# Scans in halves from PSUM without attention, and two copies and a subtraction moved between engines, in a fused Mamba, attention and MoE block

**Profiler page.** One profiled execution on the slowest core, in us unless ns is written; L12 is line 12 of the kernel. 1 busy time (PEld: TensorE's weight loads), 2 busy tenths in 40 slices (PEclk: granted clock), 3 DMA queues, 4 the chain that ended last, 5 costly groups with the idle time before them and its releaser, 6 DMA issues.

```text
span 1507.2 us, 17524 instructions
## 1 busy us (share of the span) xinstructions
PE 1104.8 (73%) x6288; PEld 457.5 (30%) x6388; DVE 1169.3 (78%) x1383; ACT 702.7 (47%) x1298; POOL 513.2 (34%) x272
## 2 busy tenths in 40 slices
PE   1345354677887898779977898788867987896894
PEld 0111111232333333323333333333333333442442
DVE  5099369799678887988798888888899889359345
ACT  0332532236833664446643674376436641560560
POOL 2344454254425433433343433443254331000000
PEclk9665856778997899979997999799989998799796
DMA  1200160030123013211122013301230120020000
GB/s 28 52 11 1 35 127 0 14 77 3 33 61 77 4 33 68 55 26 33 44 53 52 1 33 71 75 3 33 53 77 3 33 53 21 18 59 21 3 15 7
DMA packets 25965, 55.28 MB, mean 37 GB/s; under 512 B 8582, under 2 KB 8970, under 8 KB 23499
## 3 DMA queue, kind: packets, MB, share of 16 engines
q1 hardware_dynamic: 25878, 54.15, 15.7%
HBM read 28.54 MB, written 13.00 MB: 28 GB/s over the span
## 4 chain that ended last, share of the span: by engine, by line
PE 34%; DVE 29%; issue 10%; ACT 4%; POOL 4%; another core or an unknown queue 1%; DMA 0%; DVEq 0%; POOLq 0%; ACTq 0%; SPq 0%
DVE row_max L944 12%; PE ps L1368 7%; DVE state L995 7%; PE ps L1237 5%; PE ps L1353 5%; PE ps L1142 4%; PE ps L1286 3%; POOL read L676 2%; DVE drive L1004 2%; PE ps L1162 2%; ACT probs L819 2%; PE ps L1153 2%; PE ps L1147 2%; PE ps L1337 2%; PE ps L1356 1%
## 5 line engine op out<-in xcount | busy, mean ns | idle before, releaser
L676 POOL TENSOR_TENSOR read<-state,c_rep 128x1024 f32<-128x1024 f32 x128 | 305.3, 2385 | 428.4 <-DVE state L995 424.9
L819 ACT ACTIVATE probs<-ps 128x512 f32<-128x512 f32 (+3 forms) x768 | 326.9, 496 | 116.8 <-PE ps L1356 85.1
L944 DVE TENSOR_REDUCE row_max<-ps 128x1 f32<-128x640 f32 (+7 forms) x352 | 332.8, 986 | 52.3 <-PE ps L1241 50.4
L995 DVE TENSOR_TENSOR_SCAN state<-decay,drive 128x1024 f32<-128x1024 f32 x128 | 351.3, 2744 | 1.8 <-POOL read L676 1.1
L1237 PE MATMUL ps<-k_stack,q_stack 128*128 128x512 bf16 (+3 forms) x672 | 199.3, 375 | 87.6 <-DVE row_max L944 84.2
L780 ACT ACTIVATE decay<-ps,a_scale 128x512 f32<-128x512 f32 x256 | 174.8, 695 | 164.3 <-DVE state L995 91.2
L1004 DVE TENSOR_TENSOR drive<-ps,b_rep 128x512 f32<-128x512 f32 x256 | 170.9, 678 | 88.6 <-PE ps L1286 88.0
L1353 PE MATMUL ps<-q_stack,k_stack 128*128 128x512 bf16 (+3 forms) x727 | 201.7, 344 | 26.3 <-DMA q_stack<-max_parts_dram 17.8
L1286 PE MATMUL ps<-dt_rows,pick 128*128 128x512 bf16 x229 | 106.3, 464 | 94.4 <-DVE drive L1004 68.1
L1368 PE MATMUL ps<-probs,v_aug 128*32 128x512 f32 (+3 forms) x1536 | 172.2, 522 | 4.4 <-ACT acc_sb L808 1.7
L1353 PEld LDWEIGHTS ps<-q_stack,k_stack 128*128 128x128 bf16 x768 | 76.3, 102 | 225.3 <-ACT probs L819 92.5
(11 more groups left out here) (178 smaller groups left out, 1256.9 us busy)
## 6 DMA issues: line engine op xcount, KB each, us to landing
q_stack<-q_parts_dram SPq DMA_DIRECT2D x48, 192.0 KB
k_stack<-k_parts_dram SPq DMA_DIRECT2D x48, 192.0 KB
dt_rows<-read SPq DMA_DIRECT2D x96, 64.0 KB, 2.0
u_rows<-read SPq DMA_DIRECT2D x96, 64.0 KB, 2.0
k_parts_dram<-read SPq DMA_DIRECT2D x40, 128.0 KB, 2.4
q_parts_dram<-read SPq DMA_DIRECT2D x24, 128.0 KB, 2.2
xs<-in_x SPq DMA_DIRECT2D x8, 256.0 KB, 3.7
residual<-in_x SPq DMA_DIRECT2D x8, 256.0 KB, 9.3
```

The costliest lines, as they stand in the source:

```text
L676: pool.tensor_tensor(read[:, k % (2 * NG), :], state[:, k % 2, :], c_rep[:, :], ALU.mult)\
L819: act.activation(probs[:, e % (2 * QUAD), 0:w], bank_of(("scores", e))[:, 0:w], ACT.Exp, scale=SCALE).then_inc(exped.sem, 1)
L944: dve.tensor_reduce(row_max[:, i, h0:h0 + nh], scores[:, :, 0:P * (i + 1)], AX.X, ALU.max, negate=True).then_inc(row_maxed.sem, 1)
L995: dve.tensor_tensor_scan(state[:, k % 2, :], decay[:, k % 2, :], drive[:, k % 3, :], 0.0, ALU.mult, ALU.add).then_inc(scanned.sem, 1)
```

**Old kernel.**

| | before |
|---|---|
| time, median of 3 runs | 1510.98 us (1506.77 to 1511.43) |
| the profiled execution's own time / its span | 1508.97 us / 1507.2 us |
| mean granted TensorE clock | 0.859 |
| busy: TensorE / VectorE / ScalarE / GpSimd | 1104.8 / 1169.3 / 702.7 / 513.2 us |
| chain that ended last: TensorE / VectorE / ScalarE / GpSimd | 34% / 29% / 4% / 4% |
| VectorE row maxima (L944) | 332.8 us in 352 |
| VectorE scans (L995) | 351.3 us in 128 |
| VectorE drives (L1004) | 170.9 us in 256 |
| ScalarE decays (L780) | 174.8 us in 256 |
| GpSimd reads (L676) | 305.3 us in 128 |

**Task.**

```python
def _selective_scan(xc, dt, Bmat, Cmat, A, D):
    def step(h, inp):
        dt_t, B_t, C_t, x_t = inp
        dA = jnp.exp(dt_t[..., None] * A)
        dBx = dt_t[..., None] * B_t[:, None, :] * x_t[..., None]
        h = dA * h + dBx                       # 128 channels x 16 states, along 1024 tokens
        y = jnp.einsum('bdn,bn->bd', h, C_t)
        return (h, y)
    ...
    return jnp.swapaxes(ys, 0, 1) + xc * D
...
x = x + silu(group_norm(mamba(x)))             # per batch
t = _to_tokens(x)                              # (8, 1024, 64)
t = t + attention(layer_norm(t))               # 8 heads of 8 channels, causal, softmax
t = t + experts(layer_norm(t))                 # 8 experts of 64x64, the best 2 weighted
return _from_tokens(t, x)
```

**Patch.** In the two iterations that scan without attention, VectorE multiplies u by B in the bank of PSUM itself and scans each half of 512 tokens right after it, from that bank; the second half starts from the last state of the first. The bank comes free with the scan of its half. In iterations with attention the drives and scans stay as they were. In all iterations ScalarE, no more VectorE, copies V from PSUM and the turned row maxima. ScalarE copies q and k from PSUM to SBUF a second time, in f32, and GpSimd, no more VectorE, subtracts the high part from that copy. The signal `scanned` counts half chunks. The convolution's gating on VectorE stands two steps earlier, ScalarE's first `mid` stands behind `take_t1`, and one fold of TensorE stands one round later.

```diff
         UNITS_IN = (4, 0, 2, 1, 1, 1, 2, 0, 2, 1, 2, 2, 0, 2, 1, 1, 0, 0, 1, 1, 2, 1, 2, 1, 0, 1, 0, 1)
-        FOLDS = ((0, 0, 12), (0, 1, 7), (1, 0, 20), (1, 1, 20))
+        FOLDS = ((0, 0, 12), (0, 1, 8), (1, 0, 20), (1, 1, 20))
         TURNS = ((0, "attn_t", 0), (1, "attn_t", 1), (2, "proj", 0), (6, "xn_t", 0), (8, "xn_t", 1),
...
         driven = signal("driven", UNITS)
-        scanned = signal("scanned", NJ)
+        scanned = signal("scanned", UNITS)
         skipped = signal("skipped", 1)
...
         xn_ready = [signal("xn_ready_1", 1), signal("xn_ready_2", 1)]
+        qk_copied = signal("qk_copied", 1)
         qk_rest = signal("qk_rest", 1)
...
             kind, n = user
-            return {"early": (row_maxed, p), "dt": (decayed, c), "u": (driven, c), "scores": (exped, b), "heads": (attn_ready, b),
+            return {"early": (row_maxed, p), "dt": (decayed, c), "u": (driven, c) if b else (scanned, c), "scores": (exped, b), "heads": (attn_ready, b),
                     "attn_t": (attn_t_copied, f), "proj": (t2_ready, f), "xn_t": (xnt_copied[1], f),
...
+                    def qk_less_high():
+                        pool.wait_ge(qk_copied.sem, qk_copied.at(p, 1))
+                        pool.tensor_tensor(rest_qk, rest_qk, qk_part[0], ALU.subtract).then_inc(qk_rest.sem, 1)
+
                     def qk_less_mid():
...
                                         (p, normalise_first), (c, lambda: less_mid(0)), (c, lambda: less_mid(1)),
-                                        (p, qk_less_mid)):
+                                        (p, qk_less_high), (p, qk_less_mid)):
                         if batch:
...
-                            pool.wait_ge(scanned.sem, scanned.at(c, k + 1))
+                            pool.wait_ge(scanned.sem, scanned.at(c, NH * (k + 1)))
                             if k >= 2 * NG:
...
+                    def take_values():
+                        if not b.is_first:
+                            act.wait_ge(values_added.sem, values_added.at(b, 0))
+                        act.wait_ge(v_ps.sem, v_ps.at(b, 1))
+                        act.copy(v_aug[:, :, :, 0:DH], banks(0).rearrange("p (i h d) -> p i h d", h=H, d=DH))\
+                           .then_inc(v_copied.sem, 1)
+
                     def take_xn_t():
...
                         act.copy(qk_part[0], banks(2, 2)).then_inc(qk_high.sem, 1)
+                        act.copy(rest_qk, banks(2, 2)).then_inc(qk_copied.sem, 1)
...
                                         (c, softplus_end), (p, group_norm), (c, take_c), (c, lambda: high(0)),
-                                        (c, lambda: high(1)), (c, lambda: mid(0)), (p, take_t1), (c, lambda: mid(1)),
-                                        (p, take_xn_t), (p, high_qk), (p, mid_qk)):
+                                        (c, lambda: high(1)), (b, take_values), (p, take_t1), (c, lambda: mid(0)),
+                                        (c, lambda: mid(1)), (p, take_xn_t), (p, high_qk), (p, mid_qk)):
                         if batch:
...
                         if k >= 2:
-                            act.wait_ge(scanned.sem, scanned.at(c, k - 1))
+                            act.wait_ge(scanned.sem, scanned.at(c, NH * (k - 1)))
                         j = chunk(k)[2]
...
+                    def take_max_t():
+                        act.wait_ge(max_t_ps.sem, max_t_ps.at(b, 1))
+                        act.copy(max_t[:, :], banks(ACC).bitcast(BF16)[0:3 * H, :]).then_inc(max_t_copied.sem, 1)
+
                     def copy_sums(n):
...
                         act.wait_ge(low_parts.sem, low_parts.at(c, 2))
-                    for s, units, turns in ROUNDS:
+                    for n, (s, units, turns) in enumerate(ROUNDS):
                         if b and s is not None:
...
                             decay_unit(units[0])
+                        if b and n == 0:
+                            take_max_t()
                         if b and s is not None:
...
-                    def take_values():
-                        if not b.is_first:
-                            dve.wait_ge(values_added.sem, values_added.at(b, 0))
-                        dve.wait_ge(v_ps.sem, v_ps.at(b, 1))
-                        dve.tensor_copy(v_aug[:, :, :, 0:DH], banks(0).rearrange("p (i h d) -> p i h d", h=H, d=DH))\
-                           .then_inc(v_copied.sem, 1)
-
                     def channel_statistics():
...
-                    def qk_less_high():
-                        dve.wait_ge(qk_high.sem, qk_high.at(p, 1))
-                        dve.tensor_tensor(rest_qk, banks(2, 2), qk_part[0], ALU.subtract).then_inc(qk_rest.sem, 1)
-
                     def gated():
...
                     beside = (
-                        (5, p, gate_scan), (9, c, convolved), (7, c, gated), (11, p, channel_statistics),
+                        (5, p, gate_scan), (7, c, convolved), (7, c, gated), (11, p, channel_statistics),
                         (13, p, group_variance), (17, p, group_scale), (22, p, gate_group_norm),
-                        (24, b, take_values), (26, p, centre_first), (29, p, lambda: variance(0, p)),
-                        (41, p, qk_less_high))
+                        (26, p, centre_first), (29, p, lambda: variance(0, p)))
                     for s in range(NSCORE):
...
-                    def take_max_t():
-                        dve.wait_ge(max_t_ps.sem, max_t_ps.at(b, 1))
-                        dve.tensor_copy(max_t[:, :], banks(ACC).bitcast(BF16)[0:3 * H, :])\
-                           .then_inc(max_t_copied.sem, 1)
+                    def scan_half(k2):
+
+                        k, h = k2 // 2, k2 % 2
+                        dve.wait_ge(decayed.sem, decayed.at(c, k2 + 1))
+                        dve.wait_ge(driven.sem, driven.at(c, k2 + 1))
+                        if h == 0 and k >= 2:
+                            dve.wait_ge(read_out.sem, read_out.at(c, k - 1))
+                        if h:
+                            dve.wait_ge(scanned.sem, scanned.at(c, k2))
+                        dve.tensor_tensor_scan(state[:, k % 2, halves(h)], decay[:, k % 2, halves(h)],
+                                               bank_of(("u", k2)), state[:, k % 2, BANK - 1:BANK] if h else 0.0,
+                                               ALU.mult, ALU.add).then_inc(scanned.sem, 1)
+
+                    def drive_in_bank(k2):
+
+                        dve.wait_ge(u_rep.sem, u_rep.at(c, k2 + 1))
+                        dve.tensor_tensor(bank_of(("u", k2)), bank_of(("u", k2)), b_rep[:, halves(k2 % 2)],
+                                          ALU.mult).then_inc(driven.sem, 1)
...
                         dve.tensor_tensor_scan(state[:, k % 2, :], decay[:, k % 2, :], drive[:, k % 3, :], 0.0,
-                                               ALU.mult, ALU.add).then_inc(scanned.sem, 1)
+                                               ALU.mult, ALU.add).then_inc(scanned.sem, NH)
...
                         if k >= 3:
-                            dve.wait_ge(scanned.sem, scanned.at(c, k - 2))
+                            dve.wait_ge(scanned.sem, scanned.at(c, NH * (k - 2)))
                         dve.tensor_tensor(drive[:, k % 3, halves(h)], bank_of(("u", k2)), b_rep[:, halves(h)],
...
                             for k2 in units:
-                                drive_unit(k2)
-                        if b and n == 0:
-                            take_max_t()
+                                if b:
+                                    drive_unit(k2)
+                                else:
+                                    drive_in_bank(k2)
+                                    scan_half(k2)
                         if f:
...
                             divide_heads(LAST_STEP.index(s - LAG))
-                    if c:
+                    if c and b:
                         scan(NJ - 1)
...
                                     if q == 0 and h == 0 and p:
-                                        pe.wait_ge(qk_rest.sem, qk_rest.at(p, 1))
+                                        pe.wait_ge(qk_copied.sem, qk_copied.at(p, 1))
                                     fold_round(c, q, h)
...
                                 unit(k2)

```

**After the run.** Run time went down by 1.8%.

The changed kernel took 1481.45 us, the median of 4 runs (1479.28 to 1482.58), against 1509.64 us for the kernel before in 4 runs beside it (1506.77 to 1511.43). The ratio is 0.9819, with a 95% interval of 0.9803 to 0.9834: 28 us less, where 35 were forecast.

A forecast was written before the change was run, and what follows sets the result against it. VectorE was taken to set the pace in scans without attention, and its maxima the end of first halves with attention. Savings of 16 + 17 + 2 = 35 us from 1511 gave 1476 us, range 1460 to 1491.

The forecast's parts named there:

- The scan waits for GpSimd because both its operands are in SBUF: Iterations without attention: scan takes 3.47 us, 2.28 without GpSimd's read; with one operand in PSUM it should not wait.
- That saves 0.62 us on 14 chunks in each of two iterations, 16 us after 1 us is given back: Scans without attention: a chunk falls from 4.57 to 3.95 us, 17 us over two iterations, counted as 16.
- The 1 us taken off for the later rest of q and k: Second iteration without attention: q and k's rest is ready some 2 us later, so 16 us counted, not 17.
- In iterations with attention the moved work saves 2.4 us each, 17 in all, and 2 more at the ends: Work taken off VectorE saves 2.4 us in each of seven attention iterations, 17 us, plus 2 us elsewhere.
- The subtraction of 1.22 us, 1.1 us each time: End of an attention iteration's first half: removing VectorE's subtraction among gapless maxima is worth about 1.1 us.
- the forecast's 9 us: Attention iterations: the subtraction of 1.22 us stands 9 us ahead of the next scans.
- The copy of the maxima, 1.3 us each time: Attention iterations: copy (0.67 us) leaves VectorE, comes 4 us earlier on ScalarE, TensorE's 2.62 us wait goes; counted 1.3 us.
- ScalarE's next steps hang on VectorE: Attention iterations, after the maxima's copy: the reason for counting only 1.3 us in all.
- V's copy is worth little: Attention iterations: V's copy (0.67 us) on VectorE precedes a wait for another chain, so moving it is worth little.
- 2 us more at the ends: 2 us more saved in the iteration without new scans and at the first start of attention.
- The sum, 35 us less: Whole kernel: 16 + 17 + 2 = 35 us less than 1511, predicted 1476 us.

**Why the prediction was right on the time and wrong on where it came from.**

The kernel became 28 us faster (1509.64 to 1481.45 us), and 25 of them come from the scans of the two iterations without attention. With that part alone the kernel took 1483.24 us against 1508.23. The cause is the place of one operand. VectorE's scan of `decay` and `drive`, both in SBUF, stands still while GpSimd multiplies the states by C (2.28 us with none running, 3.47 us when one ran into it); with `drive` in PSUM it runs beside it. With the same half scans but the operand in SBUF the kernel took 1529.72 us, 21 us slower than before: the first half scan of a chunk was 2.83 us long instead of 1.22, and a chunk 5.47 us instead of 3.86. So neither the halving nor the shorter distance between product and scan brings the gain by itself. This follows from the runs. Whole scans from PSUM were not run. The Trainium skill, page "SBUF — State Buffer", section "Who interferes with whom", says that a VectorE instruction with two inputs in SBUF contends with a GpSimd instruction that reads SBUF. It says too that one with at most one such input, outside the modes that use both ports, does not. The traces agree with both: the same half scan beside GpSimd's multiplication took 2.83 us with two inputs in SBUF and 1.22 us with one.

Point by point, what had been forecast:

- *The scan waits for GpSimd because both its operands are in SBUF.* Right, as above.
- *That saves 0.62 us on 14 chunks in each of two iterations, 16 us after 1 us is given back.* Right in kind, too small. A chunk took 3.87 us, not 3.95, against 4.57 to 4.58 in most chunks before. The two chunks of each iteration whose scan had not been held up by GpSimd became longer (3.39 to 3.87 us), but a few long ones (5.8 and 6.6 us) went too: from the first product to the end of the last scan 73.3 us became 62.0 and 74.8 became 63.5, 11.3 us each where 8.7 were forecast. The first of the two also had a wait for TensorE's last folds behind it that fell from 6.12 to 4.82 us. In the second, the first product came 2.0 us later behind the skip (VectorE's addition of the scan's skip term, which opens the stretch): 42.9 us against 40.9. That is not the moved subtraction, because with it put back on VectorE the first product came at 42.9 too, and with nothing moved at 42.0. The 1 us taken off for the later rest of q and k was 2.2: it now goes through a copy of ScalarE (1.02 us) and a subtraction of GpSimd (2.12 us) where VectorE needed 1.22, and with the subtraction back on VectorE that iteration's stretch was 115.2 us instead of 117.4, 1.2 us of it between the first product and the end of the last scan and 1.0 behind.
- *In iterations with attention the moved work saves 2.4 us each, 17 in all, and 2 more at the ends.* This step failed. All moved work alone made the kernel 2 us faster (1506.64 against 1508.23, ratio 0.9986 with an interval of 0.9973 to 1.0000), where 19 were forecast. Its terms:
  - *The subtraction of 1.22 us, 1.1 us each time.* This term held. Put back on VectorE it made the kernel 9 us slower (1488.65 against 1479.94 us). An iteration's first half is what lies between the skip and the splitting of the maxima; its end, from three maxima before the subtraction's place on, shrank from 10.84 to 9.51 us. Where the granted clock fell at the same places, first halves were 1.5 us shorter with the subtraction moved (53.92 against 55.38 us, 55.16 against 56.64). The next scan came 11.4 us behind the subtraction and the next product 8.8; the forecast's 9 us fit the product.
  - *The copy of the maxima, 1.3 us each time.* This is the term that failed. The copy's 0.67 us had stood in the time of one of GpSimd's multiplications by C (2.35 us), during which the next scan cannot work anyway: that scan became 3.57 us long in place of 2.98, and the drive behind it started 10.27 us after the maxima were split, 10.28 before. TensorE's wait of 2.62 us for the maxima did go; a wait of 2.80 us for ScalarE, which hangs on VectorE, took its place (1.04 before). With the copy back on VectorE the kernel was 4 to 5 us faster, at 0.9785 of before against 0.9813 and 0.9819. So moving it gained nothing; why it cost that much the traces do not show. It had been argued in the forecast that ScalarE's next steps hang on VectorE; what was not looked at is that VectorE's next step hung on GpSimd. The forecast had the rule in hand for the other iterations and did not use it here.
  - *V's copy is worth little.* No run tests it alone. What the other runs leave for it and the small shifts of order is within their uncertainty.
  - *2 us more at the ends.* They do not show. The tenth iteration, which has attention and no scan, took 111.6 us behind its maxima before and 112.2 and 110.6 us in the changed kernel's two profiled executions; what follows took 110.4 us before and 111.2 and 111.4 us after.
- *The sum, 35 us less.* It was 28: about 25 from the scans where 16 were forecast, and 2 or 3 from the rest where 19 were. The two errors went in opposite directions, and a right total was no proof of a right account.

What the subtraction gave is hidden in the two traces by TensorE's clock: the seven first halves together took 381.6 us before and 381.1 after. The seventh iteration's first half in the trace before, cut where its end begins (columns: stretch, length, busy time of TensorE, its weight loads, VectorE, ScalarE and GpSimd, granted clock, share of the DMA engines, GB/s):

```profile
753.93:798.04 44.11, 34.37 (x168) 16.35 (x172) 40.42 (x53) 18.29 (x19) 20.95 (x11) 0.92 0.22 53
798.04:808.88 10.84, 6.34 (x25) 1.96 (x24) 10.78 (x10) 2.36 (x3) 2.12 (x1) 0.84 0.54 135
```

The same two stretches in the trace after:

```profile
727.74:773.39 45.65, 38.02 (x168) 17.64 (x172) 39.97 (x52) 18.77 (x20) 20.93 (x11) 0.81 0.21 52
773.39:782.90 9.51, 5.07 (x25) 1.73 (x24) 9.47 (x9) 3.27 (x4) 4.24 (x2) 1.00 0.62 153
```

The end is 1.33 us shorter, and the part ahead of it 1.54 us longer, though VectorE had 0.45 us less to do there: TensorE, with the same 168 matmuls on record, was busy 3.65 us longer at a granted clock of 0.81 against 0.92. 1.2 us of it arise early: in four of the changed kernel's seven first halves (the sixth to the ninth iteration) the granted clock is 0.72 or 0.73 between the 6th and the 12th us behind the skip, and what follows comes 1.2 us later, while before it is 1.00 there in all seven. Seven ends of 1.33 us would make 9.3 us, and four such falls take back an estimated 4.8.

The moved work alone does not do this: with it and the old scans, four of the five first halves in iterations where every part of the pipeline runs took 54.18 us at 0.91, while with the half scans and nothing moved all five took 55.1 to 55.6 us at 0.83 to 0.85. So in these traces the lower clock went with the new scans, though not always: one first half with the new scans and the copy of the maxima on VectorE took 53.5 us at 0.94. The changed kernel's second halves ran at 0.92 to 0.95 (0.90 to 0.93 before), and all of them together took 4 us less (731.4 to 727.5 us). Why the clock falls where it does is open.

**What to carry to other kernels.**

Where VectorE and GpSimd share the work of a loop, look at the lengths of one and the same VectorE instruction: two lengths (here 2.28 and 3.47 us) that go with GpSimd's activity mean that it waits inside the instruction, where no idle time is shown; here, moving one operand to PSUM took the wait away. By the same token, work taken off VectorE just ahead of such an instruction was worth nothing here until GpSimd had ended; price it by when the next instruction can end, not by its own length. When a change has several parts, time each alone even if the sum comes out right.

**What the runs showed of the hardware that was not expected.**

- The wait inside an instruction also met an operation that the change only moved: the convolution's gating, whose two operands are both parts of `drive` in SBUF. In the third iteration it now starts with GpSimd's multiplication and is 3.40 us long, against 1.22 before. It ends 1.1 us after that multiplication, and VectorE's end of the pair of gatings stays 5.9 us behind the skip (6.2 before), so it costs nothing here. The two in the timeline of the changed kernel:

```profile
144.98 2.35 POOL L621 TENSOR_TENSOR state<-state,z_gate 128x1024 f32<-128x1024 f32 x1 [3.73 <-DVE state L869]
145.01 3.40 DVE L915 SCALAR_TENSOR_TENSOR xc<-drive 128x1024 f32<-128x1024 f32 x1
```

- The product written back into the bank of PSUM that it was read from took 0.68 us, as it did into SBUF (0.67 to 0.69 us), and a half scan from PSUM 1.22 us, half of 2.28 and 0.08 more; the second one, which starts from a state in SBUF, 1.28 us.
- The same work took 2.5 us more or less from one iteration to the next within one execution, with the granted TensorE clock: second halves of 106.17 us at 0.92 and of 103.63 us at 0.95, in turn. The time is lost in two places: in the first 6 us (clock 0.72 against 1.00, 1.1 us) and from 54 to 60 us (0.61 against 0.97, another 1.4). Differences of that size per iteration between two traces mean nothing until the clock beside them is read, slice by slice.
